# Third cross-attention: two pairs of PSUM banks change roles at each head group, projections are issued whole, value products move behind the next scores there, and the tiles come in another order

### What is the reference?

```python
q, k = _rmsnorm(x @ Wq), _rmsnorm(context @ Wk)     # per head, D3 = 8
v = context @ Wv
scores = jnp.einsum('bhnd,bhmd->bhnm', q, k) * HEAD_DIM ** (-0.5)
attn = jax.nn.softmax(scores, axis=-1)
out = jnp.einsum('bhnm,bhmd->bhnd', attn, v)        # added to x
```

### What was edited?

Banks 4 and 5, and banks 6 and 7, change roles from head group to head group: one pair takes the value products, the other the projections (its first bank) and the turnings and the output (its second). In the last batch the value products stay in banks 4 and 5 as before. Both halves of a projection are issued in one step; in such a step the value products are not issued, but in the next one, behind its scores. The steps of projections and turnings come from two tables of 15 entries. The output's turning comes one step earlier in a head group (OUT_AT 1, before 2). The tiles are taken in the order that the first batch uses (9 context tiles, 2 query tiles, 4 context tiles); the first scores of a batch then wait for the first 11 alone. The queries' transfer moves ahead of the loop that loads context tiles.

```diff
...
         PT = 4
 
         STEPS3 = NG * MC
-        OUT_AT = 2
+        OUT_AT = 1
+        REST_NORM = 2
         REST_TURN = [5, 8, 11]
-        APART = 6
-
-        def beside(at):
-
-            return {q * APART + at: q for q in range(N3)}
-
-        FIRST_HALF, SECOND_HALF, SQUARES, POWER, PAIRS, TURN = (beside(at) for at in (0, 3, 4, 5, 12, 15))
-        assert max(TURN) < STEPS3 - 3
+        STARTS3 = [1, 7, 14, 19, 24, 31, 37, 43, 49, 55, 61, 67, 73, 79, 85]
+        TURNS3 = [17, 22, 29, 34, 42, 46, 50, 58, 63, 70, 76, 82, 88, 95, 99]
+        assert len(STARTS3) == len(TURNS3) == N3 and STEPS3 == 104
+        assert all(0 < at % MC < MC - 1 for at in STARTS3 + TURNS3)
+
+        def beside(first, at):
+
+            return {step + at: q for q, step in enumerate(first)}
+
+        PROJECT, SQUARES, POWER, PAIRS = (beside(STARTS3, at) for at in (0, 1, 2, 11))
+        TURN = beside(TURNS3, 0)
+
+        def sofar(table, s):
+            return sum(1 for at in table if at < s)
+
+        def value_banks(group):
+
+            return (4, 5) if group % 2 == 0 or group >= (B - 1) * NG else (6, 7)
+
+        def side_banks(group):
+            return (6, 7) if value_banks(group) == (4, 5) else (4, 5)
+
+        def value_cols(b, n):
+            return n % 2 * S if b == B - 1 else 0
 
         assert PT * (NP - 1) == MC - 1 and N3 - PT * (NP - 1) <= PT and N3 == 2 * NG - 1
 
...
                 else:
                     sp.wait_ge(s_yland, 16 * TILES2)
                     sp.dma_start(l3_wq[:, :, :], t["L3_q"]).then_inc(l3_wland, 16)
+                if b == 1:
+                    sp.wait_ge(xT_cp, LN_CP_END)
+                if b:
+                    sp.dma_start(l3_xb[:, :, :], xT[:, :, b * S:(b + 1) * S]).then_inc(l3_xland, 16)
                 with sp.Fori(0, NP - 2) as i:
                     for m in range(PT):
                         sp.wait_ge(l3_kv, i * PT + (b * N3 + m + 1))
                         l3_tile(sp, b, i * PT + (PT + m), m)
                 sp.wait_ge(l3_kv, b * N3 + (MC - PT))
                 l3_tile(sp, b, MC - 1, 0)
-                if b == 1:
-                    sp.wait_ge(xT_cp, LN_CP_END)
-                if b:
-                    sp.dma_start(l3_xb[:, :, :], xT[:, :, b * S:(b + 1) * S]).then_inc(l3_xland, 16)
 
         def l3x_pool(g):
             first_pool(g)
...
                     if b == B - 1 and n == 0:
                         f3_root(g, 0)
                 elif j == 0 and new is not None:
-                    g.wait_ge(l3_kvd, 2 * (new * N3 + MC))
+                    g.wait_ge(l3_kvd, 2 * (new * N3 + N3))
                     stage(new, 0, b * STEPS3 + n * MC)
                 if new is not None and s in POWER:
                     power(new, POWER[s])
...
             heads = l3_heads
 
             def squares(new, q):
-                k, m = new * N3 + q, q % PT
+                k, m, c = new * N3 + q, q % PT, ORDER[q]
+                at = side_banks((new - 1) * NG + STARTS3[q] // MC)[0]
                 raw = l3_raw[m][:, :]
                 v.wait_ge(l3_kv, k + 1)
-                if q < MC:
-                    v.tensor_copy(raw, bank(6, D)).then_inc(l3_kvd, 1)
-                    v.tensor_copy(l3_v[new % 2][:, q, :, :], heads(bank(6, D, D))).then_inc(l3_kvd, 1)
+                if c < MC:
+                    v.tensor_copy(raw, bank(at, D)).then_inc(l3_kvd, 1)
+                    v.tensor_copy(l3_v[new % 2][:, c, :, :], heads(bank(at, D, D))).then_inc(l3_kvd, 1)
                 else:
-                    v.tensor_copy(raw, bank(6, D)).then_inc(l3_kvd, 2)
+                    v.tensor_copy(raw, bank(at, D)).then_inc(l3_kvd, 2)
                 v.wait_ge(l3_kvd, k * 2 + 2)
                 dve_steps.then(v, v.tensor_tensor(l3_sq[:, :], raw, raw, ALU.mult))
                 dve_steps.then(v, v.tensor_reduce(l3_ms[m][:, :], heads(l3_sq[:, :]), AX.X, ALU.add))
...
                                                   l3_rs[m][:, :].unsqueeze(2).to_broadcast([P, H3, D3]), ALU.mult))
                 both = norm.unsqueeze(2).to_broadcast([P, H3, 2, D3])
                 dst = l3_pairs[q % 2]
-                hi, lo = (dst[:, :, 0::2, :], dst[:, :, 1::2, :]) if q < MC else (dst[:, :, 0:2, :], dst[:, :, 2:4, :])
+                hi, lo = (dst[:, :, 0::2, :], dst[:, :, 1::2, :]) if ORDER[q] < MC else (dst[:, :, 0:2, :], dst[:, :, 2:4, :])
                 dve_steps.then(v, v.tensor_copy(hi, both))
                 v.tensor_tensor(lo, both, hi, ALU.subtract).then_inc(l3_pd, 1)
 
             def turned(new, q):
                 v.wait_ge(l3_T, new * N3 + q + 1)
                 v.memset(l3_none[:, :], 0.0)
-                src = bank(7).bitcast(F16).rearrange("p (g m) -> p g m", g=NG)
-                if q < MC:
-                    ins = v.tensor_copy(l3_kT[new % 2][:, :, q * P:(q + 1) * P], src)
+                at, c = side_banks((new - 1) * NG + TURNS3[q] // MC)[1], ORDER[q]
+                src = bank(at).bitcast(F16).rearrange("p (g m) -> p g m", g=NG)
+                if c < MC:
+                    ins = v.tensor_copy(l3_kT[new % 2][:, :, c * P:(c + 1) * P], src)
                 else:
-                    k = q - MC
+                    k = c - MC
                     for n in range(HG):
                         part = slice(n * W3, (n + 1) * W3)
                         ins = v.tensor_copy(l3_qT[new % 2][part, :, n, k * P:(k + 1) * P], src[part, :, :])
                 ins.then_inc(l3_Td, 1)
 
             def gather(b, n):
-                cols = n % 2 * S
+                cols, (left, right) = value_cols(b, n), value_banks(b * NG + n)
                 v.wait_ge(l3_pv, b * STEPS3 + (n + 1) * MC)
-                dve_steps.then(v, v.tensor_copy(l3_o[n % 2][:, :], bank(4, S, cols)))
-                v.tensor_tensor(l3_o[n % 2][:, :], bank(5, S, cols), l3_o[n % 2][:, :], ALU.add).then_inc(l3_od, 1)
+                dve_steps.then(v, v.tensor_copy(l3_o[n % 2][:, :], bank(left, S, cols)))
+                v.tensor_tensor(l3_o[n % 2][:, :], bank(right, S, cols), l3_o[n % 2][:, :], ALU.add).then_inc(l3_od, 1)
 
             def add_out(b, n):
                 v.wait_ge(l3_oT, b * NG + n + 1)
-                got = bank(7, TB * P).rearrange("p (k h d) -> p k h d", k=TB, h=HG)
+                got = bank(side_banks(b * NG + n + 1)[1], TB * P).rearrange("p (k h d) -> p k h d", k=TB, h=HG)
                 dve_steps.then(v, v.reciprocal(l3_rec[:, :, :], got[:, :, :, D3]))
                 dve_steps.then(v, v.tensor_tensor(l3_y[:, :, :, :], got[:, :, :, 0:D3],
                                                   l3_rec[:, :, :].unsqueeze(3).to_broadcast([P, TB, HG, D3]), ALU.mult))
...
                 if b == 0 and s == 0:
                     v.wait_ge(x_upd, X_AT[6])
                     rows_stats(v, TB, NT)
-                if b == 0 and s == OUT_AT + 1:
+                if b == 0 and s == REST_NORM + 1:
                     v.wait_ge(l3_init, 2)
-                if b == 0 and s == OUT_AT:
+                if b == 0 and s == REST_NORM:
                     rows_norm(v, 1, TB, NT)
                 if b == 0 and s in REST_TURN:
                     part = REST_TURN.index(s) + 1
...
         def l3x_tensor(pe):
             first_tensor(pe)
 
-            def project(new, q, half):
-                k, m = new * N3 + q, q % PT
-                context = q < MC
-                if half == 0:
-                    if context:
-                        pe.wait_ge(l3_cland[m], 16 * (new * len(range(m, MC, PT)) + q // PT + 1))
+            def project(b, new, q, n):
+                k, c = new * N3 + q, ORDER[q]
+                at = side_banks(b * NG + n)[0]
+                if c < MC:
+                    pe.wait_ge(l3_cland[c % PT], 16 * (new * len(range(c % PT, MC, PT)) + c // PT + 1))
+                else:
+                    pe.wait_ge(l3_xland, new * 16)
+                need(pe, l3_kvd, k * 2)
+                need(pe, l3_od, b * NG + n)
+                for half in range(DC):
+                    if c < MC:
+                        mm = pe.matmul(bank(at, 2 * D), l3_ct[c % PT][:, half, :], l3_wkv[:, half, :],
+                                       start=(half == 0), stop=(half == DC - 1))
                     else:
-                        pe.wait_ge(l3_xland, new * 16)
-                    need(pe, l3_kvd, k * 2)
-                lhs = l3_ct[m][:, half, :] if context else l3_xb[:, half, (q - MC) * P:(q - MC + 1) * P]
-                mm = pe.matmul(bank(6, 2 * D if context else D), lhs, (l3_wkv if context else l3_wq)[:, half, :],
-                               start=(half == 0), stop=(half == DC - 1))
-                if half == DC - 1:
-                    mm.then_inc(l3_kv, 1)
+                        mm = pe.matmul(bank(at, D), l3_xb[:, half, (c - MC) * P:(c - MC + 1) * P], l3_wq[:, half, :],
+                                       start=(half == 0), stop=(half == DC - 1))
+                mm.then_inc(l3_kv, 1)
 
             def turn(b, new, q, s):
```

(52 more changed lines are left out.)

### What did one profiled run look like?

One profiled execution on the slowest core, in us unless ns is written; L12 is line 12 of the kernel. 1 busy time (PEld: TensorE's weight loads), 2 busy tenths in 40 slices (PEclk: granted clock), 3 DMA queues, 4 the chain that ended last, 5 costly groups with the idle time before them and its releaser, 6 DMA issues.

```text
span 2675.6 us, 53778 instructions
## 1 busy us (share of the span) xinstructions
PE 2462.5 (92%) x19492; PEld 1720.7 (64%) x19554; DVE 1732.6 (65%) x3361; ACT 1483.6 (55%) x3292; POOL 1362.7 (51%) x933
## 2 busy tenths in 40 slices
PE   6889999979999999999999999999599798989886
PEld 4567777756777777777777777778355343444443
DVE  4346677557878777878777878777312855556446
ACT  2225454444555665555665555665112577777895
POOL 0015555434666766666666666657200675757400
PEclk8889999998999999999999999999699899999999
DMA  4212232230001000010000100003201100000100
GB/s 157 80 50 87 84 95 71 71 119 11 17 17 45 17 17 2 17 46 17 17 17 1 46 17 17 17 1 126 100 10 35 42 22 15 20 15 20 50 3 17
DMA packets 42466, 108.77 MB, mean 41 GB/s; under 512 B 5044, under 2 KB 26040, under 8 KB 37048
## 3 DMA queue, kind: packets, MB, share of 16 engines
q1 hardware_dynamic: 40424, 102.41, 11.3%
q0 software_dynamic: 768, 2.10, 0.2%
q10 hardware_dynamic: 1008, 0.79, 0.1%
HBM read 99.91 MB, written 4.98 MB: 39 GB/s over the span
## 4 chain that ended last, share of the span: by engine, by line
PE 71%; DVE 11%; issue 8%; ACT 7%; POOL 1%; DMA 1%; DVEq 0%; another core or an unknown queue 0%; SPq 0%; ACTq 0%; POOLq 0%
PE psum L1572 8%; PE psum L445 6%; PE psum L447 6%; PE psum L446 6%; ACT l_p L2287 5%; PE psum L1553 4%; PE psum L1483 4%; PE psum L1501 4%; PE psum L1498 3%; PE psum L1499 3%; PE psum L2402 3%; PE psum L2427 3%; PE psum L2440 3%; PE psum L1876 3%; PE psum L340 2%
## 5 line engine op out<-in xcount | busy, mean ns | idle before, releaser
L1212 POOL TENSOR_TENSOR xn<-xn,l_p 128x512 f32<-128x512 f32 (+1 forms) x400 | 629.4, 1573 | 182.7 <-ACT l_p L1254 166.9
L2287 ACT ACTIVATE l_p<-psum 128x1024 f32<-128x1024 f32 x416 | 395.4, 1036 | 99.3 <-PE psum L2427 97.7
L1340 DVE TENSOR_TENSOR l_plo<-l_p,l_phi 128x512 fp32r<-128x512 f32 (+1 forms) x464 | 407.9, 880 | 63.1 <-ACT l_p L1254 42.2
L1253 ACT ACTIVATE l_phi<-psum 128x512 fp32r<-128x512 f32 (+1 forms) x464 | 279.4, 602 | 221.6 <-PE psum L447 142.1
L1389 DVE TENSOR_REDUCE l_mx<-psum 128x1 f32<-128x512 f32 (+2 forms) x512 | 305.9, 617 | 38.9 <-PE psum L1553 38.4
L2264 POOL TENSOR_TENSOR l_rs<-l_ms,half_power 128x32 f32<-128x32 f32 x45 | 247.4, 5499 | 95.2 <-DVE l_ms L2311 95.2
L2440 PE MATMUL psum<-l_p,l_vs 64*32 64x256 f32 x6656 | 260.2, 378 | 25.4 <-issue 20.2
L1254 ACT ACTIVATE l_p<-psum 128x512 f32<-128x512 f32 (+1 forms) x464 | 281.5, 607 | 0.0
L1483 PE MATMUL psum<-l_m,l_ones 128*128 128x512 f32 (+1 forms) x464 | 233.3, 503 | 0.0
L1572 PE MATMUL psum<-l_w,l_ctx 128*128 128x256 f32 (+1 forms) x832 | 217.0, 383 | 8.9 <-ACT l_qa L1271 5.1
L1553 PE MATMUL psum<-l_kThi,l_qThi 128*128 128x512 f32 (+2 forms) x512 | 201.4, 432 | 4.5 <-DVE l_mx L1389 2.1
(11 more groups left out here) (391 smaller groups left out, 5170.5 us busy)
## 6 DMA issues: line engine op xcount, KB each, us to landing
w_stage<-in_L_w_dram SPq DMA_DIRECT2D x76, 384.0 KB, 3.1
l_w<-in_L_w_qkv_dram SPq DMA_DIRECT2D x16, 1024.0 KB, 4.9
l_ct<-in_ctx_tiles_dram SPq DMA_DIRECT2D x52, 128.0 KB, 2.1
c_T<-in_ctx_T_dram SPq DMA_DIRECT2D x4, 1601.0 KB
l_ctx<-in_ctx_T_dram SPq DMA_DIRECT2D x4, 1601.0 KB, 6.8
c_N<-in_ctx_dram SPq DMA_DIRECT2D x4, 1536.0 KB
s_wg<-in_L_gate_dram SPq DMA_DIRECT2D x4, 1024.0 KB, 12.0
s_wu<-in_L_up_dram SPq DMA_DIRECT2D x4, 1024.0 KB, 14.0
```

What stands on the lines that cost most here:

```text
L1212: g_.tensor_tensor(l2_acc[k][0:r, :], first[0:r, :], l2_p[c % 3][0:r, :], ALU.add)\
L1340: v.tensor_tensor(l2_plo[c % 3][0:r, :], l2_p[c % 3][0:r, :], l2_phi[c % 3][0:r, :].bitcast(F32), ALU.subtract)\
L2287: act.activation(l3_p[ring(odd, c)][:, :], psum[:, (c % 2) * 2 * BANK:(c % 2 + 1) * 2 * BANK], ACT.Exp, scale=float(D3) ** -0.5).then_inc( ...
```

### What were the times without the change?

| what | before |
|---|---|
| median time of 3 runs | 2675.55 us |
| the profiled execution's own time / its span | 2677.45 us / 2675.6 us |
| TensorE matmul busy over the span | 2462.5 us (92%) |
| ScalarE busy over the span | 1483.6 us (55%) |
| VectorE / GpSimd busy over the span | 1732.6 us (65%) / 1362.7 us (51%) |
| mean granted clock of TensorE | 0.969 |
| 2150 to 2200 us: PE / DVE / ACT / POOL busy, of 50 us | 47.68 / 30.16 / 38.28 / 38.26 us |
| 2450 to 2500 us: PE / DVE / ACT / POOL busy, of 50 us | 46.54 / 30.21 / 38.25 / 37.41 us |
| 2550 to 2600 us (last batch): PE / DVE / ACT / POOL busy, of 50 us | 44.97 / 25.69 / 48.71 / 2.63 us |
| exponentials in 2510 to 2590 us (last batch) | 83, in 76.65 us of ScalarE |

### Did it help?

Faster: a run takes 0.78% less time than it did.

The changed kernel takes 2653.15 us (median of 5 runs, 2650.98 to 2657.14) against 2675.55 us before: a ratio of 0.9922, with a 95% interval of 0.9908 to 0.9937. That is 22 us, where 42 were forecast. The profiled execution spans 2651.1 us, against 2675.6.

What follows compares the result with a forecast made beforehand. ScalarE's steps and breaks (112 us a batch) and TensorE's work (108) lie close; with group-end collisions, 118 was taken against 132 before. Saving 14 in each of three batches, 42 us, gave 2634 us, range 2614 to 2657.

Steps and rivals of the forecast that it cites:

- In the first three batches neither engine is full; TensorE and ScalarE wait for each other: From 2130 to 2495 us before the change, ScalarE idles 89.7 us, nearly all waiting for scores: 1.27 us a step.
- One break of ScalarE's run per tile rather than two, at 0.8 us idle, and 0.96 us for each step: First three batches: fifteen breaks, about 2.7 us against 1.9 in hand, and 104 steps make 112 us a batch.
- The value products' stops for the gather go away: At head group ends: stops of up to 1.83 us, 18.9 us in the stretch, go as the gather leaves the values' way.
- 118 us a batch, 14 saved in each of three: First three batches: 118 us each against 104 x 1.27 = 132 before, 42 us saved in all.
- collisions at group ends: Some head group ends still collide with VectorE's squares, so a batch is taken as 118 us rather than 112.
- The last batch stays as it is: The last batch: no change in its time, so all savings come from the other three.
- The way to a slower kernel: 2.1 us of projection with its values held back starves ScalarE: At projections: TensorE's backlog costs ScalarE 0.3 us more on each of 45 tiles, 2689 us; chance of slower 0.04.

Runs made afterwards that it cites:

- two starts moved: The changed kernel with two entries of the projections' table moved, 79 to 81 and 85 to 86: 2653.99 us, ratio 0.9916 to the kernel before.

### Why was the prediction right in its direction and its range, and too high in the gain?

The kernel before was 2675.55 us, the changed one 2653.15. The main cause of the gain is that a head group's first value products no longer wait until VectorE has gathered the sums of the group before. With that single wait put back into the changed kernel it took 2677.0 us, the time of the kernel before within the noise: the whole gain was gone. But the exchange of banks was seen to pay only together with whole projections. Whole projections with values behind them, in the old banks, took 2673.3 us (nothing gained); halves in the new banks took 2688.6 us; the changed kernel 2653.2 us. Here the parts don't add up. The kernel with halves had to squeeze four of them into neighbouring steps, so how much each part needs the other isn't measured cleanly, and the new order of tiles had no run of its own. The measured time lies only 4 us inside the upper end of the range, 2657: the range held by its width, and not by the sum.

*In the first three batches neither engine is full; TensorE and ScalarE wait for each other.* Right. ScalarE's idle time in 2130 to 2495 us fell from 89.7 to 69.7 us, with 307 exponentials in place of 288, and its work on one stayed at 1.03 us.

*One break of ScalarE's run per tile rather than two, at 0.8 us idle, and 0.96 us for each step.* The step was right in kind and too small in size. The idle time in the trace is 0.96 us, and the steps behind a break come slower, at 1.08 and 1.06 us for 0.92 and 0.90, as TensorE is still catching up. Six steps with the projection of a context tile take 6.87 us; the forecast's 6 x 0.96 + 0.8 was 6.56. Against 7.19 before that is 0.32 us a tile, 4.2 us a batch of 13 such tiles. The two query tiles, whose projections take 1.13 us, cost less than forecast (six steps in 6.04 us). The forecast named this and the gather side by side; with whole projections in the old banks alone, the tiles' part was lost again, at the group ends and to a lower clock behind them.

*The value products' stops for the gather go away.* Right, and the larger part. Waits of value products in that stretch fell from 18.9 to 6.2 us, though the output's turning, moved one step ahead, now waits for the same gather (us in total, times, longest):

```profile
PE psum L2497 <- DVE l_o L2362: 8.6, 7, 2.0
```

The forecast put nothing for this.

*118 us a batch, 14 saved in each of three.* This term of the sum failed. Batches took 128.3, 122.3 and 123.9 us, for 133.5, 131.1 and 131.1: 5.2, 8.8 and 7.2 us saved. The forecast was 112 us, from the steps and the breaks, and 6 us for collisions at group ends. Batches 2 and 3 miss 118 by 4.3 and 5.9 us. The break's size is 3.0 of that (0.31 us more at 13 context tiles, 0.5 less at 2 query tiles). The other part is TensorE's clock, for which the sum had nothing: it fell to half in one head group of batch 2 and in two of batch 3, at about 1.6 us each; the kernel before had no such spell in its batches. In the three batches the changed kernel had five, about 8 us in all. Batch 1 misses 118 by 10.3 us; the forecast took the three as alike, while the first was the longest before the change too, by 2.4 us, and is so by 6.0 now. Why it grew wasn't looked into. The other 0.9 of the smaller gain is that batches 2 and 3 took 131.1 us before and not the 132 of the forecast.

With break and clock taken off, 5.7 and 5.8 us are left for the group ends. So the forecast's 6 us were about right. That is luck, as they came from no row, and only in part for the reason given, VectorE's squares ahead of the gather. The dearest end is one that the change itself makes. In the new tile order the second query tile is turned just ahead of a group's end. The exchange makes the next group's values wait for its four copies by VectorE (2.8 us), and TensorE stands for 2.05 us; behind it a projection runs at half the clock. That seventh group takes 18.65 us, its neighbours 15.16 and 12.17. The kernel before also waited for these copies, but once a batch, for 1.6 us, ahead of the next batch's first scores. This is read from the trace and was not taken away in a run of its own.

*The last batch stays as it is.* Wrong by 1.9 us: 99.0 us before, 100.9 after. The earlier output comes while TensorE is still behind from its stop at the group's start, and holds up the next scores: the exponential there starts 1.17 us behind the one ahead of it, for 0.92 before. With the output back in the third step of a group the batch took 99.5.

*The way to a slower kernel: 2.1 us of projection with its values held back starves ScalarE.* It didn't come about. With the values of each step in their own step again the kernel was slower than the changed one, 2661.1 us.

### What carries over to other kernels?

Here two buffers of sums lay in different columns of the same PSUM banks, and the writer still had to wait for the reader; in different banks it didn't, which was worth the whole gain. Such idle time can stand under the label "issue" (17.6 of 18.9 us here), and is found by comparing the start after it with the end of the reader. A loop in which one engine has only two results in hand is worth a table of what stands between its steps: a part that gives nothing alone may still be needed by the others, so it isn't yet refuted. When a bank gets a second role, every use of the first role becomes something that the second waits for; here a copy of 2.8 us just ahead of the exchange cost a pause of 2.05 us, so long copies are better placed early in a group (not tried here). And variants that differ by a few us are to be compared group by group at the same granted clock: two of the variants here seemed to gain in a group or a batch, only because the clock had fallen less often.

### What did the runs show of the hardware?

The changed kernel keeps TensorE busier and yet has its clock lowered where the kernel before had not. Granted clock (the column behind the five busy times, which stand with their counts) over 330 us, before and then changed:

```profile
2150.00:2480.00 330.00, 301.42 (x6771) 134.65 (x6759) 186.70 (x496) 250.29 (x262) 227.53 (x79) 1.00 0.06 18
```

```profile
2150.00:2480.00 330.00, 313.40 (x7129) 150.99 (x7121) 202.61 (x527) 265.72 (x276) 238.01 (x84) 0.97 0.06 17
```

One such place, in the seventh head group of batch 2 of the changed kernel:

```profile
2339.17 0.40 PE L2453 MATMUL psum<-l_qT,l_kT 64*32 64x512 f16 x8
2339.32 2.10 DVE L2355 COPY l_qT<-psum 32x1024 f16<-32x1024 f16 x3
2341.44 0.42 DVE L2361 COPY l_o<-psum 128x256 f32<-128x256 f32 x1
2341.62 0.67 PE L2486 MATMUL psum<-l_p,l_vs 64*32 64x256 f32 x16 [2.05 <-ACT l_p L2304]
...
2342.71 3.29 PE L2422 MATMUL psum<-l_wkv,l_ct 128*128 128x512 f32 x4
```

```profile
2336.00:2340.00 4.00, 3.57 (x120) 1.83 (x104) 3.32 (x9) 3.90 (x5) 1.91 (x2) 1.00 0.02 4
2342.50:2346.00 3.50, 3.50 (x15) 1.15 (x21) 1.84 (x6) 1.02 (x1) 1.87 (x3) 0.58 0.00 0
```

The releaser named for the wait is ScalarE, whose exponentials ended at 2340.93; the copies of the query tile (L2355) end at 2341.42, 0.20 us before TensorE goes on. Behind the pause of 2.05 us the granted clock is 0.58 on average, between its two levels of 1.2 and 2.4 GHz (it falls to the lower one at 2343.04 us), and a projection takes 3.29 us for 1.98 elsewhere. The same length of pause doesn't always do it. In the third head group the output's turning has a stop of 2.00 us for the gather in both batch 2 and batch 3:

```profile
2278.00:2290.00 12.00, 10.00 (x267) 5.02 (x244) 8.30 (x22) 8.96 (x10) 7.82 (x5) 1.00 0.09 25
2400.00:2412.00 12.00, 10.00 (x215) 4.76 (x206) 7.60 (x20) 7.35 (x8) 7.45 (x4) 0.86 0.04 12
```

In batch 2 the clock stayed at 1.00 and the group took 16.7 us; in batch 3 it was 0.86 over 2400 to 2412 us and the group took 18.3 us, on the same instructions. With two starts moved, the seventh group took 17.6 us without a spell and 19.1 with one. One such spell is thus worth about 1.6 us, and which batch gets it changed from kernel to kernel. In the first three batches of all eight kernels each spell stands at or right behind a pause of TensorE of 1.96 to 3.13 us, but not each such pause has one: with the gather's wait back, three of 2.86 us had none. The kernel before, whose longest pause there is 1.83 us, had no spell. The Trainium skill, TensorE: Matmul & The Clock Gate, Part 1 (the HAM clock gate), gives the clock gate these two levels and puts the lower one down to an idle engine. The trace agrees with the levels (matmuls of a projection start 0.85 us apart in the slow spell, 0.43 otherwise) and with idle time ahead of the fall.
